# Linear attention in 64-token squares: both squares of a head in one matmul, the query-state product added after the turn

## The chip, the cores and the metric

The kernel runs on the 8 cores of one Trainium2 chip. The cores do not talk to each other; each works on half of one of four sequences. The time of a run is that of the slowest core, in device microseconds (us). A core has five engines with a queue of instructions each: TensorE (PE: matmuls; PEld: the loads of its stationary operand), VectorE (DVE), ScalarE (ACT), GpSimd (POOL) and SyncE (SP, which only issues DMAs here). They wait for each other through semaphores. Matmuls write into PSUM, which has 8 banks of 512 fp32 values per partition.

## What is computed

A six-layer transformer with positive-feature linear attention on x of 4 x 1024 x 128, and then three low-rank-adapted linear pairs with norms. The part that the change touches, per layer:

```
phi(x) = exp(+-(x omega) - |x|^2/2)                        # 16 features for each of 16 heads
scores = where(causal, phi(Q) phi(K)^T, 0)                 # inside a chunk
num = scores V + phi(Q) kv_pre                             # kv_pre: sum of phi(K)^T V over all earlier chunks
den = scores 1 + phi(Q) ks_pre                             # ks_pre: the same sum of phi(K)
a   = num / (den + 1e-6)
h1  = layer_norm(x + a Wo);  x = layer_norm(h1 + relu(h1 W1) W2)
```

The result does not depend on how long a chunk is, since what is not in the masked square comes from the running sum ("the state"). In the code every value row has a ninth element 1, so that num and den come from the same products; a head's 8 values and its 1 lie in a slot of 16.

## The kernel before

A **task** is 256 tokens of one layer (two chunks of 128), and there are 24: 4 per layer. The last layer needs only the keys of its first two tasks (P0, P1), so 22 are worked in full. A core that holds the late half of a sequence has the early half as its first two blocks; the other cores gate those keys to zero. Within a task:

- `logits` (L591) and ACT's exponentials give phi_q, phi_k and `phi_q_by_parity`, in which the features of every other head are zero: an array row group of 32 holds two heads of 16 features, and the two are told apart by that zero (index `par`).
- `scores(t, f)` (L491), one call for each half f of the heads: 8 matmuls of 256 columns and 8 of 128, each on 32 rows and 64 columns of the array, into banks 0 to 3. For a chunk of 128 tokens it makes the two diagonal 64x64 squares and the full square below the diagonal. `mask` (L1382, DVE) multiplies them by 0 or 1 on the way to SBUF, 2 banks at a time, so 4 times per task.
- `attend_chunks` (L520): 32 matmuls of 128 columns, in which 32-column stationary tiles of `v_padded` stand side by side in four column groups of the array; the scores move. The result is by feature (value slots on partitions, tokens along the free axis).
- `attend_state` (L540): 16 matmuls of 128 columns on 32x32 tiles of the array add the query-state product onto it, with the state stationary. ACT copies the sum (`attn_copy`, L1099), `attention_by_token` (L615) turns it with four 128x128 transposes, `divide` (L1389, L1393) divides by den, and `attention_by_feature` (L606) turns it back for `out_projection` (L599).
- `key_values` (L556) makes a chunk's key-value sums, `add_state` (L1455) adds them to the state: four small DVE operations per task.
- `values` (L599, then L1469 on DVE) makes `v_padded`; `first_product`/`first_product_low` (L649, L656) and `second_product` (L669) are W1 and W2; `project` and `project_low` (L568, L573) are the query and key projections. `attention_sum` (L1478), `feed_forward_sum` (L1485), `statistics_1`/`_2` (L1316, L1402, L1410), POOL's reciprocal roots (L1782, L1786) and `normalise_1`/`_2` (L1418, L1430) are the two layer norms. `h1_by_feature` and `x_by_feature` (L606) turn their results for PE.

The work is staged as a software pipeline. `layers(it)`, written once for each engine, runs for `it` from -1 to 18 and says in which order the engine takes the steps of tasks it+1 to it-3; the last tasks are in a list of their own, `end()`. Bank numbers are in two tables, `STEADY` and `END`; a step that claims a bank waits until its last user is read out. The order in each queue is fixed, so an engine that waits for one step holds everything that stands behind it.

## Time and profile before

| | before |
|---|---|
| median of 3 runs (lowest to highest) | 339.47 us (338.87 to 339.53) |
| profiled execution, slowest core, first to last instruction | 337.4 us |
| PE busy | 319.4 us (95%) |
| DVE / ACT / POOL busy | 244.4 / 215.7 / 155.0 us (72 / 64 / 46%) |
| PE in the chain that ended last | 84% |
| granted TensorE clock | 1.00 to 297 us, 0.98 after |

A busy time counts the stretches in which at least one instruction of the engine is under way, so overlapping matmuls count once. The granted clock is the share of the full 2.4 GHz that the throttle lets through. The chain follows the work back from the last instruction. The time of a run is some 2 us above the profiled span.

### The profile page before, as it was taken

How to read it: one execution, taken by the hardware profiler on the slowest of the kernel's cores; microseconds unless marked ns; L12 is line 12 of the kernel's file. 1: busy time of each engine (PE TensorE's matmuls, PEld its weight loads, DVE VectorE, ACT ScalarE, POOL GpSimd, SP SyncE). 2: the span in 40 equal slices, each digit the busy share in tenths (PEclk: the TensorE clock that was granted, in tenths of full speed). 3: DMA queues.
4: the chain of work that ended last, by engine and by line, in shares of the span. 5: the costliest groups of instructions: out<-in, count | busy, mean ns of one | idle time of the engine just before them, and what ended most of it. 6: DMA issues, size and time to landing. Idle time of an engine off the chain costs nothing.

```text
span 337.4 us, 15259 instructions; the slowest of 8 cores (333.4 to 337.4 us)
## 1 busy us (share of the span) xinstructions
PE 319.4 (95%) x6409; PEld 269.1 (80%) x6409; DVE 244.4 (72%) x565; ACT 215.7 (64%) x463; POOL 155.0 (46%) x233
## 2 busy tenths in 40 slices
PE   8978999999999999999999999999999997899993
PEld 7866888788888888888888888888878775668873
DVE  4577678678778778878678878778759557666865
ACT  2535867767876876876776876776864693535340
POOL 3511547525636624735533744543737253035432
PEclk9999999999999999999999999999999999999998
DMA  7202200110200020100120100021700000000000
GB/s 121 103 2 96 67 3 4 33 53 16 67 4 2 33 66 5 65 4 2 35 65 4 65 4 16 22 65 17 208 6 4 0 3 2 4 2 2 1 3 31
DMA packets 4631, 11.00 MB, mean 33 GB/s; under 512 B 652, under 2 KB 2004, under 8 KB 4564
## 3 DMA queue, kind: packets, MB, share of 16 engines
q1 hardware_dynamic: 4032, 9.66, 9.4%
q8 instruction: 52, 0.85, 1.0%
q10 hardware_dynamic: 532, 0.37, 0.9%
q14 instruction: 15, 0.12, 0.1%
HBM read 9.76 MB, written 0.26 MB: 30 GB/s over the span
## 4 chain that ended last, share of the span: by engine, by line
PE 84%; DVE 5%; issue 5%; ACT 4%; POOL 2%; POOLq 0%; DVEq 0%; ACTq 0%
PE banks L520 11%; PE banks L669 11%; PE banks L491 11%; PE banks L591 7%; PE banks L606 7%; PE banks L599 6%; PE banks L649 6%; PE banks L540 4%; PE banks L624 3%; PE banks L568 3%; PE banks L615 3%; PE banks L656 3%; PE banks L556 2%; PE banks L475 2%; PE banks L573 2%
## 5 line engine op out<-in xcount | busy, mean ns | idle before, releaser
L1382 DVE TENSOR_TENSOR scores_masked<-banks,causal 128x1024 f32<-128x1024 f32 x88 | 103.8, 1219 | 24.2 <-PE banks L491 22.4
L1782 POOL TENSOR_TENSOR ln_rstd<-ln_var_eps,minus_half 128x2 f32<-128x2 f32 x22 | 15.5, 705 | 74.7 <-DVE ln_var_eps L1402 74.3
L520 PE MATMUL banks<-scores_masked,v_padded 128*32 128x128 f32 x1408 | 45.3, 274 | 1.6 <-issue 1.2
L669 PE MATMUL banks<-w_ffn,ff_feat 128*128 128x128 f32 x352 | 43.8, 276 | 0.4 <-ACT ff_feat L1138 0.4
L491 PE MATMUL banks<-phi_q_by_parity,phi_k 32*64 32x256 f32 (+1 forms) x1408 | 42.3, 334 | 1.4 <-DVE scores_masked L1382 0.5
L1056 ACT ACTIVATE lines_squares<-banks,b_qk 128x256 f32<-128x256 f32 x92 | 36.1, 474 | 10.4 <-PE banks L573 10.4
L669 PEld LDWEIGHTS banks<-w_ffn,ff_feat 128*128 128x128 f32 x352 | 41.3, 192 | 1.2 <-issue 0.6
L520 PEld LDWEIGHTS banks<-scores_masked,v_padded 128*32 128x32 f32 x1408 | 38.2, 110 | 3.1 <-issue 3.1
L1138 ACT ACTIVATE ff_feat<-banks,tables_by_feature 128x256 f32<-128x256 f32 x88 | 36.7, 479 | 5.5 <-PE banks L656 4.0
L491 PEld LDWEIGHTS banks<-phi_q_by_parity,phi_k 32*64 32x64 f32 x1408 | 27.7, 131 | 12.6 <-issue 4.4
L1073 ACT ACTIVATE phi_q<-banks 128x512 f32<-128x512 f32 x22 | 13.2, 598 | 35.9 <-PE banks L591 35.9
L1066 ACT ACTIVATE phi_q_by_parity<-banks,other_head_bias 128x512 f32<-128x512 f32 x44 | 30.3, 691 | 1.7 <-PE banks L591 1.7
L1786 POOL TENSOR_TENSOR ln_rstd<-ln_var_eps,minus_half 128x2 f32<-128x2 f32 x22 | 15.3, 695 | 33.9 <-DVE ln_var_eps L1410 33.8
L1805 POOL TENSOR_TENSOR x_feat_lo<-x_feat,x_feat_hi 128x256 fp32r<-128x256 f32 x24 | 17.7, 737 | 19.9 <-ACT x_feat L1110 10.1
L649 PE MATMUL banks<-h_feat_hi,w_hi 128*128 128x256 f32 x88 | 26.1, 320 | 0.0
L1455 DVE SCALAR_TENSOR_TENSOR state<-banks,head_parity,state 128x32 f32<-128x32 f32 x84 | 17.2, 246 | 8.4 <-PE banks L556 6.2
L1810 POOL TENSOR_TENSOR h_feat_lo<-h_feat,h_feat_hi 128x256 fp32r<-128x256 f32 x22 | 16.2, 738 | 14.4 <-ACT h_feat L1122 14.4
L649 PE MATMUL banks<-h_feat_hi,w_lo 128*128 128x256 f32 x88 | 22.6, 280 | 0.0
L1430 DVE TENSOR_SCALAR x_normed_cur<-ln_in,ln_stats,ln_rstd 128x128 f32<-128x128 f32 x40 | 12.0, 343 | 13.7 <-POOL ln_rstd L1786 12.9
L1106 ACT ACTIVATE attn_feat<-banks 128x256 f32<-128x256 f32 x22 | 8.5, 385 | 18.9 <-PE banks L606 18.8
L1099 ACT ACTIVATE attn_num_den<-banks,den_eps 128x512 f32<-128x512 f32 x22 | 15.1, 686 | 7.9 <-PE banks L540 6.8
L591 PE MATMUL banks<-lines_squares,w_lines 32*64 32x256 f32 x368 | 17.1, 399 | 3.1 <-DVE scores_masked L1382 1.6
(155 smaller groups left out, 734.2 us busy)
## 6 DMA issues: line engine op xcount, KB each, us to landing
w_ffn<-packed_w_ffn SPq DMA_DIRECT2D x6, 512.0 KB, 4.0
layer_rows<-packed_layer_rows SPq DMA_DIRECT2D x5, 512.0 KB, 3.7
w_attn<-packed_w_attn SPq DMA_DIRECT2D x5, 256.0 KB, 2.6
x_in_tok<-x SPq DMA_DIRECT2D x4, 128.0 KB, 5.9
q_int<-packed_q_int SPq DMA_DIRECT2D x1, 384.0 KB, 5.4
lora_a<-packed_lora_a SPq DMA_DIRECT2D x1, 384.0 KB, 7.6
q_bias_rows<-packed_q_bias SPq DMA_DIRECT2D x1, 384.0 KB, 9.2
layer_rows<-packed_layer_rows SPq DMA_DIRECT2D x1, 320.0 KB, 8.0
```

The lines of the kernel that those rows point to most:

```text
L491: return nc.tensor.matmul(P[where, g, CH * at:CH * at + CH * (halves.stop - halves.start)], k, q.rearrange("p h a i -> p (h a i)"), start= ...
L520: ins = nc.tensor.matmul(attn_bank(f)[to:to + 32, CH * s:CH * s + CH], VP[:, buf, s, 8 * f + 2 * g + par, :], SM[:, f, g, 1 - s, :, par, : ...
L591: ins = nc.tensor.matmul(logit_banks(t, keys)[to:to + 64, f, :], w.rearrange("p h c -> p (h c)"), QS[rg, t % 2, keys, what, :], start=(wha ...
L599: ins = nc.tensor.matmul(chunks(step, t)[:, s, :], feats[:, CH * s:CH * s + CH], w, start=True, stop=True)
L606: ins = nc.tensor.transpose(chunks(step, t)[:, s, :], tok[:, s, :], IDN[:, :])
L649: nc.tensor.matmul(half(step, t, i), w[:, l % 2, 128 * f:128 * f + 128], HFH[:, buf, :], start=(i == 0 and n == 0), stop=False, skip_group ...
L669: ins = nc.tensor.matmul(chunks("W2", t)[:, s, :], Y[:, t % 2, f, CH * s:CH * s + CH], WD[:, l, f, :], start=(first and s == 0 and f == ti ...
L1056: ins = nc.scalar.activation(QS[:, t % 2, n, what, :], half(step, t), function, bias=BQK[:, LAYERS * n + l:LAYERS * n + l + 1], scale=S_X)
L1066: return nc.scalar.activation(QE[:, t % 2, :, par, :].rearrange("p (f q) i -> p f q i", f=2), logit_banks(t, False).rearrange("p f (q i) - ...
L1138: ins = nc.scalar.activation(Y[:, t % 2, f, :], half(step, t, i), ACT.Relu, bias=column("bf1", t // NBLK * FT + f))
L1382: nc.vector.tensor_tensor(SM[:, f, 2 * pair:2 * pair + 2].rearrange("p g s h a i -> p g s (h a i)"), by_chunk_, MASK[:, :, :, :, :].rearra ...
L1805: nc.gpsimd.tensor_tensor(XL[:, t % 2, :], XT[:, t % NBLK, :], XH[:, t % 2, :].bitcast(F32), ALU.subtract).then_inc(xl_ready, 1)
```

## The change

Three things are changed in the attention, and the order of everything is written anew.

1. **Squares of 64 tokens.** Only the diagonal 64x64 squares are scored and masked. What lies below them now comes from the state, which is kept at every 64 tokens: two 64-token halves of a chunk use two halves (slots) of the value columns. A head's two squares (h = 0, 1) lie on the two halves of the partitions, and since `v_padded` holds the values of the first half in the first 16 columns and those of the second in the last 16, one matmul over all 128 partitions does both. Tokens are laid out so that a task's 256 tokens are two chunks of two 64-token halves.
2. **State product by token.** `attend_state` has its operands exchanged: the queries are stationary (64 columns), the state moves (2 heads x 16), and it adds onto the result that is already turned, in banks 0 to 3. `attention_by_token` therefore runs before it, and `divide` after it, from four banks.
3. **State.** `own_sums` keeps a head's own part of the sums, `sums_of_chunks` adds the two halves, `add_state` is one operation per chunk instead of two.

In `layers` of PE the order is now squares, `h1_by_feature`, `keys_by_token`, turn, state product, `x_by_feature`, both parts of W1, `attention_by_feature`, all scores, and `second_product` is split, with its second part at the end. In `end()` the products that prepare the low-rank weights are earlier. The core of the diff:

```diff
-STEADY = [("AVM", 1, (4, 5)), ("HT", 2, (6,)), ("KT", 0, (7,)), ("SC0", 0, (0, 1, 2, 3)), ("XD", 3, (6,)),
+STEADY = [("AVM", 1, (4,)), ("HT", 2, (6,)), ("KT", 0, (5,)), ("T", 1, (0, 1, 2, 3)), ("XD", 3, (6,)),
...
-                    for g in range(4):
-                        product(g, first, 0, slice(0, 2), 1, first)
-                        product(g, second, 1, slice(0, 2), 0, second)
-                    for g in range(4):
-                        product(g, first, 1, slice(0, 1), 0, first)
-                        ins = product(g, second, 0, slice(1, 2), 2, second)
+                    for s in range(CPT):
+                        for g in range(4):
+                            rg = slice(32 * g, 32 * g + 32)
+                            for h in range(2):
+                                at, to = CH * s + HALF * h, CH * (2 * f + s)
+                                ins = nc.tensor.matmul(P[HALF * h:HALF * h + HALF, g, to:to + CH],
+                                                       PK[rg, buf, f, at:at + HALF],
+                                                       QE[rg, buf, 4 * f + 2 * s + h].rearrange("p a i -> p (a i)"),
+                                                       start=True, stop=True, skip_group_check=True)
...
+                def attend_squares(t, part):
+                    if part == 0:
+                        emptied(pe, "VP", t)
+                        claim(pe, "AVM", t)
+                        pe.wait_ge(scores_masked, 2 * nth(t))
+                    for g in (2 * part, 2 * part + 1):
+                        for s in range(CPT):
+                            for n in range(4):
+                                to, (f, par) = CH * g + HALF * s, divmod(n, 2)
+                                ins = nc.tensor.matmul(whole("AVM", t)[32 * n:32 * n + 32, to:to + HALF],
+                                                       VP[:, buf, s, 8 * f + 2 * g + par, :], SM[:, buf, g, f, s, par, :],
+                                                       start=True, stop=True, skip_group_check=True)
...
+                def attend_state(t, h):
+                    pe.wait_ge(state_1 if h else state_0, t + 1)
+                    at_s = ((1 - buf, 1, NEXT), (buf, 0, NEXT)) if h == 0 else ((buf, 0, LATE), (buf, 1, LATE))
+                    for f in range(2):
+                        for g in range(4):
+                            for s, (b, chunk, k) in enumerate(at_s):
+                                ins = nc.tensor.matmul(attended_tokens()[HALF * s:HALF * s + HALF, g, 2 * f:2 * f + 2, slots],
+                                                       PQ[rg, buf, f, at:at + HALF], SF[rg, b, chunk, f, :, k, :],
+                                                       start=False, stop=True, skip_group_check=True)
...
                 def attention_by_token(t):
                     claim(pe, "T", t)
-                    pe.wait_ge(o_copied, nth(t))
-                            ins = nc.tensor.transpose(whole("T", t)[:, at:at + CH], OS[:, f, s, :], IDN[:, :])
+                    emptied(pe, "AVM", t)
+                    for g in range(4):
+                        ins = nc.tensor.transpose(P[:, g, 0:CH], OS[:, g, :], IDN[:, :])
+                    ins.then_inc(o_turned, 1)
...
+                def own_sums(t):
+                    nc.vector.tensor_tensor(KVS[:, :, :, :, :, :].rearrange("p s f a h c -> p (s f) a (h c)"),
+                                            key_sums(t).rearrange("p s f (a x) -> p (s f) a x", a=2),
+                                            PARM[:, :].unsqueeze(1).unsqueeze(3).to_broadcast([128, 2 * CPT, 2, 32]),
+                                            ALU.mult).then_inc(drained[banks_of("KV", t)[0]], 1)
...
+                    for h in range(2):
+                        rows_ = slice(HALF * h, HALF * h + HALF)
+                        ins = nc.vector.tensor_tensor(VP[rows_, t % 2].rearrange("p s n x -> p (s n) x")[:, :, SLOT * h:SLOT * h + DH],
+                                                      chunks("VP", t)[rows_].rearrange("p s (n d) -> p (s n) d", d=DH),
+                                                      BV[rows_, t // NBLK].rearrange("p s (n d) -> p (s n) d", d=DH), ALU.add)
```

On PE, one pass of `layers` began like this before (`L520` squares and lower squares against the values, `L540` state product, `L491` scores, `L615` turn):

```order
L520 MATMUL banks<-scores_masked,v_padded 32x128 x32
L606 MATMUL banks<-identity,h_normed 128x128 x2
L624 MATMUL banks<-identity,phi_k 128x128 x4
L540 MATMUL banks<-phi_q,state 32x128 x16
L491 MATMUL banks<-phi_q_by_parity,phi_k 64x256 x8
L491 MATMUL banks<-phi_q_by_parity,phi_k 64x128 x8
L606 MATMUL banks<-identity,x_normed_cur 128x128 x2
```

and now begins so (the same steps are `L528`, `L550`, `L626`; the two W1 parts follow):

```order
L528 MATMUL banks<-scores_masked,v_padded 32x64 x32
L619 MATMUL banks<-identity,h_normed 128x128 x2
L635 MATMUL banks<-identity,phi_k 128x128 x4
L626 MATMUL banks<-identity,attn_num_den 128x128 x4
L550 MATMUL banks<-state,phi_q 64x2x16 x32
L619 MATMUL banks<-identity,x_normed_cur 128x128 x2
```

The turn has moved ahead of the state product, and the scores, which stood between the state product and the turn of x, are gone from there. Later in the same pass on PE, from the turn of the attention to the end of the pass, there now stands:

```order
L619 MATMUL banks<-identity,attn_tok 128x128 x2
L506 MATMUL banks<-phi_q_by_parity,phi_k 64x128 x32
...
L680 MATMUL banks<-w_ffn,ff_feat 128x128 x4
L612 MATMUL banks<-w_attn,x_feat 128x128 x2
L603 MATMUL banks<-lines_squares,w_lines 64x256 x8
L603 MATMUL banks<-lines_squares,w_squares 64x256 x8
L567 MATMUL banks<-v_padded,phi_k_tok 32x64 x16
L680 MATMUL banks<-w_ffn,ff_feat 128x128 x4
```

The value product (L612 of x_feat) was ahead of the second scores and is now directly ahead of the logits. DVE's pass, from the masks on, was before (a pass ends where `ln_in<-banks,h_bias_tok`, the feed-forward sum, stands):

```order
L1382 TENSOR_TENSOR scores_masked<-banks,causal 128x1024 x2
L1389 RECIPROCAL den<-banks 128x32
L1393 TENSOR_TENSOR attn_tok<-banks,den 128x256
L1469 TENSOR_TENSOR v_padded<-banks,layer_rows 128x16x2x8
L1382 TENSOR_TENSOR scores_masked<-banks,causal 128x1024 x2
L1485 TENSOR_TENSOR ln_in<-banks,h_bias_tok 128x256
L1478 TENSOR_TENSOR ln_in<-banks,x_tok 128x256
```

and is now, from the masks through the whole next pass up to the turn of x (`L1462` own sums, `L1471` sums of the halves, `L1490` state):

```order
L1399 TENSOR_TENSOR scores_masked<-banks,causal 128x1024 x2
L1505 TENSOR_TENSOR v_padded<-banks,layer_rows 64x32x8 x2
L1514 TENSOR_TENSOR ln_in<-banks,x_tok 128x256
L1334 BN_STATS ln_stats<-ln_in 128x6
L1423 TENSOR_SCALAR ln_var_eps<-ln_stats 128x2
L1462 TENSOR_TENSOR key_sums_own<-banks,head_parity 128x256
L1439 TENSOR_SCALAR h_normed<-ln_in,ln_stats,ln_rstd 128x128 x2
L1521 TENSOR_TENSOR ln_in<-banks,h_bias_tok 128x256
L1334 BN_STATS ln_stats<-ln_in 128x6
L1431 TENSOR_SCALAR ln_var_eps<-ln_stats 128x2
L1471 TENSOR_TENSOR key_sums_own<-key_sums_own 128x8x16
L1490 TENSOR_TENSOR state<-key_sums_own,state 128x128 x2
L1451 TENSOR_SCALAR x_normed_cur<-ln_in,ln_stats,ln_rstd 128x128 x2
```

Two of the four masks are gone, the values have become two operations on 64 partitions each and stand behind the masks, and the feed-forward sum has moved behind the first norm.

## Rows read from the trace of the kernel before

**Rows 1.** Windows: busy us (instructions) by engine, clock, DMA, in four stretches

```profile
core 6: us, PE busy (x) PEld busy (x) DVE busy (x) ACT busy (x) POOL busy (x), PEclk, DMA share, GB/s
0.00:35.13 35.13, 29.89 (x479) 24.82 (x480) 22.33 (x48) 15.82 (x35) 11.64 (x32) 1.00 0.30 78
35.13:246.69 211.56, 210.12 (x4720) 178.84 (x4707) 162.68 (x354) 154.74 (x333) 109.22 (x155) 1.00 0.13 37
246.69:297.12 50.43, 46.19 (x975) 37.06 (x962) 34.01 (x79) 31.11 (x65) 18.50 (x25) 1.00 0.01 3
297.12:337.40 40.28, 33.23 (x284) 28.41 (x284) 25.35 (x86) 14.04 (x32) 15.69 (x22) 0.98 0.03 8
```

**Rows 2.** Timeline, PE, one task: start us, duration us, engine, line, operation

```profile
183.99 1.95 PE L520 MATMUL banks<-scores_masked,v_padded 128*32 128x128 f32 x64
...
185.87 0.44 PE L606 MATMUL banks<-identity,h_normed 128*128 128x128 f32 x2
...
186.15 0.60 PE L624 MATMUL banks<-identity,phi_k 128*128 128x128 f32 x4
...
186.68 0.67 PE L540 MATMUL banks<-phi_q,state 32*32 32x128 f32 x32
...
187.27 0.91 PE L491 MATMUL banks<-phi_q_by_parity,phi_k 32*64 32x256 f32 x32
...
188.11 0.44 PE L606 MATMUL banks<-identity,x_normed_cur 128*128 128x128 f32 x2
...
188.31 0.36 PE L649 MATMUL banks<-h_feat_hi,w_hi 128*128 128x256 f32 x1
...
189.11 0.60 PE L615 MATMUL banks<-identity,attn_num_den 128*128 128x128 f32 x4
...
191.82 0.37 PE L568 MATMUL banks<-x_feat_hi,w_qk_hi 128*128 128x256 f32 x1
...
192.61 1.95 PE L669 MATMUL banks<-w_ffn,ff_feat 128*128 128x128 f32 x16
...
194.39 0.61 PE L599 MATMUL banks<-w_attn,attn_feat 128*128 128x128 f32 x4
...
194.93 0.23 PEld L591 LDWEIGHTS banks<-lines_squares,w_lines 32*64 32x64 f32 x16
194.93 0.69 PE L591 MATMUL banks<-lines_squares,w_lines 32*64 32x256 f32 x16
...
195.98 0.46 PE L556 MATMUL banks<-v_padded,phi_k_tok 128*32 128x32 f32 x32
...
196.27 0.98 PE L520 MATMUL banks<-scores_masked,v_padded 128*32 128x128 f32 x28
```

**Rows 3.** Timeline, DVE, the same task

```profile
185.06 0.59 DVE L1418 TENSOR_SCALAR h_normed<-ln_in,ln_stats,ln_rstd 128x128 f32<-128x128 f32 x2
...
185.56 0.43 DVE L1316 BATCH_NORM_STATS2 ln_stats<-ln_in 128x6 f32<-128x256 f32 x1
...
186.03 0.17 DVE L1410 TENSOR_SCALAR ln_var_eps<-ln_stats 128x2 f32<-128x2 f32 x1
...
187.00 0.60 DVE L1430 TENSOR_SCALAR x_normed_cur<-ln_in,ln_stats,ln_rstd 128x128 f32<-128x128 f32 x2 [0.80 <-POOL ln_rstd L1786]
...
188.29 2.36 DVE L1382 TENSOR_TENSOR scores_masked<-banks,causal 128x1024 f32<-128x1024 f32 x2 [0.69 <-PE banks L491]
...
191.29 0.41 DVE L1469 TENSOR_TENSOR v_padded<-banks,layer_rows 128x256 f32<-128x256 f32 x1
...
195.04 0.42 DVE L1478 TENSOR_TENSOR ln_in<-banks,x_tok 128x256 f32<-128x256 f32 x1
...
195.96 0.17 DVE L1402 TENSOR_SCALAR ln_var_eps<-ln_stats 128x2 f32<-128x2 f32 x1
```

**Rows 4.** Timeline, PE, the first scores and the logits behind them

```profile
15.37 1.01 PE L491 MATMUL banks<-phi_q_by_parity,phi_k 32*64 32x256 f32 x32 [0.36 <-ACT phi_q L1073]
...
22.54 0.69 PE L591 MATMUL banks<-lines_squares,w_lines 32*64 32x256 f32 x16 [1.20 <-DVE scores_masked L1382]
```

**Rows 5.** Timeline, PE, the longest stop inside the steady stretch

```profile
160.52 1.07 PE L520 MATMUL banks<-scores_masked,v_padded 128*32 128x128 f32 x30 [0.54 <-issue]
```

More of the change, by code:

```diff
@@ L66 @@
 FOR_ALL, FOR_INPUTS = ("KP", "LQK", "KT", "VP", "KV"), ("XD",)
[L67 removed]
+KEYS_BANK = 2
 START_BANK, TABLES_BANK = 2, 4
@@ L275, in sandwich @@
         GF = QS[:, 0]
+        LBT, WR, WM = (WA[:, l, 0:2 * D].rearrange("p (n d) -> p n d", n=2) for l in range(3))
         P = ctx.enter_context(nc.psum_tensor("banks", [128, 8, 512], F32))
```

790 lines of the change are left out of this document (388 added, 402 removed).

## The prediction

> **What bounds the kernel now.** I read the windows first, then the timeline of PE through one task, then DVE's beside it. The windows [rows 1] show four stretches: a start of 35.1 us, 17 passes of the pipeline in 211.56 us, the handwritten end of 50.4 us and a tail of 40.3 us. In the 17 passes PE is busy for 210.12 of 211.56 us at clock 1.00: nothing but PE's own work sets their time. One pass is the distance between two first matmuls of L520, 196.27 - 183.99 = 12.28 us [rows 2]; the mean is 211.56/17 = 12.44, because now and then PE stops inside L520 (the longest [rows 5]; 17 x 0.16 = 2.7 us in all). DVE has 162.68/17 = 9.6 us of work in a pass and finds slack everywhere. So the question is what PE's pass costs after the change, and whether a wait appears where there was none.
>
> **PE's own sum.** A step costs the distance to the next step's start [rows 2]. The profile counts two instructions for each fp32 matmul.
> - Squares: 64 instructions of 128 columns took 185.87 - 183.99 = 1.88 us, in sixteen rounds of four column groups, 0.11 us a round and 0.1 for starting and ending. Now the same 64 have 64 columns: 16 x 0.056 + 0.15 = 1.05 us. That a round can be so short is shown by L556, whose 32 instructions of 32 columns with the same shape of weights took 196.27 - 195.98 = 0.29 us, eight rounds of at most 0.036. Gain 0.83.
> - Scores: two calls of 0.84 us (188.11 - 187.27). Each has 2 rounds of 256 and 2 of 128 columns over eight tiles; 768 columns at 0.833 ns are 0.64, so starting and ending cost 0.20. Now both calls stand together: 8 rounds of 128 columns are 0.85, plus 0.19 once, 1.04. Gain 0.64.
> - Key sums: 32 instructions of 64 instead of 32 columns, 0.29 to 0.49. Loss 0.20.
> - State product: before 32 instructions in 187.27 - 186.68 = 0.59 us. Now 64, of 32 columns, with 64 columns of queries to load for each. No row has this shape. From below: eight rounds at L556's 0.03 plus 0.19, 0.43. From above: 64 at L520's pace of 0.029 us an instruction, 1.9. I take 0.6, because sixteen loads of that very shape (32*64) are through in 0.23 us, their latency included [rows 2], about 0.05 us for each round of eight; 8 x 0.05 + 0.19.
> - Order: the turn and the copy of keys side by side, scores between steps of another shape, the two projections parted: each change of shape costs 0.08 to 0.11 more or less; net +0.1.
>
> Sum 12.28 - 0.83 - 0.64 + 0.20 + 0.01 + 0.1 = 11.1 us per pass.
>
> A rule of the Trainium skill speaks against the squares (TensorEngine Tiling (Array Packing), section Performance Considerations: a matmul carries about 60 cycles of overhead, so one with a free dimension of 1 takes as long as one with 60, and a dimension that is already small should not be split further). Read as a price for each instruction, 25 ns, it would make squares and state product 1.6 us each and the pass 12.7. L556's 9 ns an instruction is against that reading.
>
> **The loop that I think sets the pass.** The new order ties PE and DVE into a ring. PE's value product now stands directly ahead of the logits; behind it DVE does, in order: values, attention sum, statistics, [POOL root] own sums, first norm, feed-forward sum, statistics, sums of halves, two state additions, second norm; the second norm feeds PE's turn of x, and all of PE's work from there to the next value product stands behind that.
>
> DVE's part, counted from the start of the logits [rows 3]:
> - 0.15 until the product can be read (the mask began 188.29 - 188.11 = 0.18 after the step behind the scores);
> - values, 2 x 0.41 = 0.82: each half has 256 elements a partition, as the one operation had, and fewer partitions save nothing. This has no row; from below 0.41, from above 0.92;
> - attention sum and statistics up to the variance, 195.96 - 195.04 = 0.92;
> - variance to POOL and back to the norm, 187.00 - 186.03 = 0.97; own sums (256 elements, 0.42) fit into it;
> - first norm 185.56 - 185.06 = 0.50; feed-forward sum and statistics 0.92; variance 0.20;
> - sums of halves and the first addition, 128 elements each and each waiting for the one before: 0.33 each, from the 0.34 of a 128-element norm (from below 0.22, from above 0.47, a 256-element operation with its handover); second addition 0.25 until the norm may start (POOL's root is back by then);
> - second norm 0.60 and 0.06 to PE.
>
> Sum 0.15 + 0.82 + 0.92 + 0.97 + 0.50 + 0.92 + 0.20 + 0.66 + 0.25 + 0.66 = 6.05 us. PE's part [rows 2]: turn of x 0.20; W1 twice 0.80 (189.11 - 188.31) less 0.08; turn of the attention 0.31; scores 1.04; projections 0.79 (192.61 - 191.82) plus 0.08 for parting them; output product 0.44; half of W2 0.89 (1.78/2); value product 0.54. Together 5.81. **Ring: 11.86 us per pass**, 0.75 more than PE's own sum; PE idles that long, mostly at the turn of x.
>
> Other waits stay behind this one. The turn of the attention follows the squares by 0.9 (handover 0.2, ACT's copy 0.69) where PE has 0.7 of other work; it ends 4.9 into the ring, when the first state addition is ready too (5.1), and the state product ends at 5.7, ahead of 6.05. Divide (reciprocal 0.35 and two multiplications) ends 7.1 and is wanted at 7.8. The masks (2.36 [rows 3], 4 in a pass before) end 0.4 ahead of the value product's end; were the scores later, the masks would be next.
>
> 17 x (12.44 - 11.86) = 9.9 us. The stops inside L520 [rows 5] now fall ahead of a wait and are mostly covered; I leave 0.6 uncovered: **-9.3**.
>
> **Start.** The first scores begin at 15.37, wait for the exponentials, and the logits behind them waited for four masks until 22.54 [rows 4]. Now there are two, 2.36 us behind scores that end near 16.5: logits at 19.2, key sums 0.2 longer, so 3.1 us earlier. The next pass, full of waits for the same masks, gives some 0.8 (bounds 0 and 2). **-3.9.**
>
> **End and tail.** In the 50.4 us PE is busy for 46.2 [rows 1]. It has 3.5 squares (3.5 x 0.83), 3 scores (3 x 0.64) and 5 key sums (-1.0): 3.8 less; DVE has six masks of 1.2 less. I take **-4** (0 to -8, as the order is new). In the tail half a square step (0.4), the state product no longer ahead of the copy (0.2), and low-rank weights that are now prepared earlier: **-2** (0 to -4).
>
> Sum against the profiled execution: 337.4 - 9.3 - 3.9 - 4 - 2 = 318.2 us. The median of the runs stands 2.1 us above the profiled span, so **320 us**.
>
> **Rivals.**
> - *PE's own sum sets the pass* (11.2). For: each of DVE's handovers is short, and a few of them may overlap more than I count. Against: ten steps would each have to be 0.07 shorter. 17 x 1.24 = 21.1 instead of 9.3: 308 us. 0.15.
> - *The ring is longer*: two half-partition operations or a late POOL (its roots stand behind 1.5 us pieces of other work) add 0.4 to 0.9 to 6.05. Every 0.1 costs 1.7 us: 327 to 335. 0.17. Beside it, the Trainium skill (VectorE: DVE Perf Modes, section Two Vector instructions with no wait between them) says that an operation starting in another quadrant of partitions than the last waits for it to finish; the sum holds full durations there already.
> - *Small matmuls are paced by instruction, not by column* (slower). If squares and state product keep L520's 0.029 us for each of 64 instructions, they cost 1.9 us each: PE's pass is 11.1 + 0.85 + 1.3 = 13.25, 17 x 0.81 = +13.8, the start gains 2.5, end and tail nothing: 351 us. It decides from 1.5 us more in a pass than I count (the end then gains nothing), of 2.15 possible. Against it stands L556 at 0.009. 0.06.
> - *The two effects cancel*, a ring near 13 with the gains of start and end: 339. 0.02.
>
> **How the numbers follow.** My forecast, 313 to 326, has 0.60. The rivals have 0.15, 0.17, 0.06 and 0.02. The range takes in most of the first rival and of the second: 308 to 331. A measurement tells about 0.2% (0.7 us) from no change. Faster 0.92, within 0.2% 0.02, slower 0.06.
>
> **What would show it.** Steps: squares 1.0 to 1.1 us, both scores 1.0 to 1.1, key sums 0.5, state product 0.5 to 0.8. Ring: every pass 11.7 to 12.0, PE waiting 0.3 to 0.7 for `x_normed_cur` and 0.2 for `attn_num_den`, none for the masks. Logits of the second task near 19.2. I am wrong if a square step takes over 1.5, if PE does not wait in the pass (then the first rival), or if DVE's way from the values to the second norm takes over 6.5.

## The result: 343.6 us, slower, and the profile after

The changed kernel takes 343.6 us (median of four runs, 341.5 to 345.3) against 339.2 us: a ratio of 1.0136, 95% interval 1.0091 to 1.0182. 320 us were predicted. The slowest core of the profiled execution:

```profile
span 339.8 us, 16541 instructions; the slowest of 8 cores (335.7 to 339.8 us)
## 1 busy us (share of the span) xinstructions
PE 306.3 (90%) x7095; PEld 261.2 (77%) x7095; DVE 219.5 (65%) x567; ACT 213.8 (63%) x463; POOL 154.7 (46%) x225
...
## 4 chain that ended last, share of the span: by engine, by line
PE 64%; DVE 14%; issue 10%; POOL 7%; ACT 4%; POOLq 0%; DVEq 0%; ACTq 0%
```

"issue" is time in which an engine stands still and the profile shows nobody that it waits for; it will matter. The four stretches of [rows 1], here on core 2:

```profile
core 2: us, PE busy (x) PEld busy (x) DVE busy (x) ACT busy (x) POOL busy (x), PEclk, DMA share, GB/s
0.00:31.53 31.53, 24.05 (x494) 19.45 (x498) 18.86 (x48) 16.09 (x35) 11.24 (x25) 1.00 0.31 87
31.53:245.64 214.11, 206.25 (x5258) 176.88 (x5247) 142.02 (x354) 154.19 (x335) 107.96 (x152) 0.99 0.12 37
245.64:296.62 50.98, 43.89 (x1054) 36.79 (x1053) 32.50 (x80) 29.80 (x63) 19.79 (x26) 0.97 0.01 3
296.62:339.80 43.18, 32.07 (x307) 28.05 (x306) 26.16 (x86) 13.68 (x32) 15.70 (x22) 0.93 0.02 7
```

PE has 3.9 us less work in the 17 passes, but was idle for 1.4 us before (core 6) and is now for 7.9 (core 2), and the clock column is under 1.00 in three stretches. One core is one sample, so from here on I use the mean of all eight, cut at the first squares of the second task, of the eighteenth (16 passes later) and of the last one (O1). "Idle" counts PE's gaps over 60 ns, without the wait of 1.6 us ahead of its first matmul; "half" is the number of stretches at half clock on the eight cores together, the last 8 us of the kernel left out (nearly all are 3.4 us long).

| kernel | start | 16 passes | end | tail | idle: start, passes, end, tail | half |
|---|---|---|---|---|---|---|
| before | 33.6 | 198.7 | 60.4 | 42.4 | 4.0, 1.4, 3.6, 3.1 | 0 |
| after | 32.0 | 198.7 | 62.2 | 44.8 | 5.6, 6.0, 7.6, 6.8 | 14 |

So the mean core is 2.6 us longer: 1.6 won at the start, nothing in the passes, 1.8 and 2.4 lost in end and tail. The time is that of the slowest core, and the cores now differ more: over the four runs it stood 3.6 us above their mean, over 35 runs of the kernel before, made beside e9 to e12, 1.6. So of the 4.4 us some 2.6 are in the mean core, and the rest is about that wider spread.

**A pass with no disturbance** takes 12.06 us (156.14 to 168.20), which is also the sum of its steps' medians over the 128 passes of the eight cores; that sum is meant below by "the undisturbed pass". Before it was 12.29. The mean pass was 12.42 before and is 12.42 now: so 0.13 us of it was disturbance before, and 0.36 is now. Beside [rows 2]:

```profile
156.14 1.10 PE L528 MATMUL banks<-scores_masked,v_padded 128*32 128x64 f32 x64
157.18 0.44 PE L619 MATMUL banks<-identity,h_normed 128*128 128x128 f32 x2
157.45 0.60 PE L635 MATMUL banks<-identity,phi_k 128*128 128x128 f32 x4
158.15 0.63 PE L626 MATMUL banks<-identity,attn_num_den 128*128 128x128 f32 x4
158.71 0.86 PE L550 MATMUL banks<-state,phi_q 32*64 32x32 f32 x64
159.50 0.44 PE L619 MATMUL banks<-identity,x_normed_cur 128*128 128x128 f32 x2
...
161.51 1.21 PE L506 MATMUL banks<-phi_q_by_parity,phi_k 32*64 32x128 f32 x64
162.64 0.39 PE L580 MATMUL banks<-x_feat_hi,w_qk_hi 128*128 128x256 f32 x1
...
165.47 0.69 PE L603 MATMUL banks<-lines_squares,w_lines 32*64 32x256 f32 x16
...
166.53 0.65 PE L567 MATMUL banks<-v_padded,phi_k_tok 128*32 128x64 f32 x32
167.11 1.16 PE L680 MATMUL banks<-w_ffn,ff_feat 128*128 128x128 f32 x8
168.20 0.49 PE L528 MATMUL banks<-scores_masked,v_padded 128*32 128x64 f32 x20
```

Squares 157.18 - 156.14 = 1.04 us, scores 1.13, key sums 0.58, state product 0.79, the half of W2 ahead of the squares 1.09 (its other half 0.89). No wait stands behind x_normed_cur (L619 at 159.50): DVE had finished it before (beside [rows 3]):

```profile
158.57 0.60 DVE L1451 TENSOR_SCALAR x_normed_cur<-ln_in,ln_stats,ln_rstd 128x128 f32<-128x128 f32 x2
```

**Three things that the trace of before did not have** (there PE stopped for nobody only inside the squares). First, 36 of the 128 passes have a state step of 1.15 instead of 0.79 us. In all of them one of the two operations of DVE's second norm meets POOL's h_feat_lo, as here: 1.06 us for the pair instead of 0.60, and PE waits. The meeting alone is not enough. The 36 long operations (0.78 to 0.88 us instead of 0.34) are those beside which POOL's began between 0.02 us before and 0.07 us after their own start. Beside 112 others it began 0.08 us or more after theirs, and none of them took over 0.35 us; neither did the 88 of the kernel before, where it began 0.18 us or more after.

```profile
146.22 1.06 DVE L1451 TENSOR_SCALAR x_normed_cur<-ln_in,ln_stats,ln_rstd 128x128 f32<-128x128 f32 x2
```

```profile
146.47 0.73 POOL L1855 TENSOR_TENSOR h_feat_lo<-h_feat,h_feat_hi 128x256 fp32r<-128x256 f32 x1 [0.29 <-ACT h_feat L1140]
```

```profile
147.34 0.44 PE L619 MATMUL banks<-identity,x_normed_cur 128*128 128x128 f32 x2 [0.29 <-DVE x_normed_cur L1451]
```

Second, stops of PE inside the scores that wait for nobody. The longest of this core:

```profile
173.94 0.65 PE L506 MATMUL banks<-phi_q_by_parity,phi_k 32*64 32x128 f32 x18
176.49 1.42 PE L506 MATMUL banks<-phi_q_by_parity,phi_k 32*64 32x128 f32 x44 [1.91 <-issue]
```

What the DMA queues moved in the 6.8 us up to then, and in the 1.1 us behind it:

```profile
## 3 DMA queue, kind: packets, MB, share of 16 engines
q1 hardware_dynamic: 141, 0.52, 24.8%
issues: line engine op xcount, KB each, median us to landing
w_ffn<-packed_w_ffn SPq DMA_DIRECT2D x1, 512.0 KB, 6.0
```

```profile
q8 instruction: 1, 0.02, 5.3%
q1 hardware_dynamic: 2, 0.00, 2.6%
```

Between 167.4 and 174.2 us no block of instructions came, only a weight load (it ran from 171.8 to 174.3); the 16 KB block that PE needed came at 174.3, and PE went on 1.3 us after its end. Otherwise a block comes every 3 to 7 us in the passes; there are 57 in the span (52 before, and 47 in e5 below, which has some 60 PE and as many PEld instructions less in each task and is otherwise the same: so the blocks are PE's). In the passes of the eight cores there are 36 such stops of over 0.15 us, 15.8 us in all, most of them 1.2 to 1.6 us behind the end of a block. The 21 with a load under way just ahead of the block make 12.7 us of it. Before there were 26, 10.2 us, all in the squares and none beside a load.

Third, the clock. Each of the 14 stretches begins in or up to 2 us behind a stop of PE of over 0.5 us, in a pass, in the end or in the tail. Not every such stop is followed by one. The tail's on this core (two windows, and the rows around them):

```profile
314.40:316.60 2.20, 0.00 (x0) 0.00 (x0) 2.10 (x9) 0.00 (x0) 1.40 (x3) 1.00 0.00 0
316.60:320.00 3.40, 2.95 (x11) 2.61 (x12) 2.01 (x8) 0.75 (x2) 1.52 (x2) 0.51 0.00 0
```

```profile
317.05 1.22 PE L813 MATMUL banks<-identity,x_tok 128*128 128x128 f32 x4 [2.69 <-DVE x_tok L1614]
318.07 1.06 PE L824 MATMUL banks<-q_bias_rows,identity 128*128 128x256 f32 x2
```

PE waits 2.69 us for x_tok where before it had the low-rank weights to do, and its next steps take 1.2 and 1.1 us at 1.2 GHz instead of 0.7 and 0.6. The stop of 2.7 us stands on all eight cores; on five the clock fell in it or 1.5 us behind it, on cores 1, 3 and 5 it stayed at 1.00. From that matmul on the tail takes 21.8 to 21.9 us on these three and 22.4 to 23.5 on the five. Ahead of that x_tok stands a second meeting of DVE and POOL: the output additions took 1.53 us for two (0.61 before), since POOL's h_bias_tok of O1 now runs just there.

```profile
310.06 1.53 DVE L1599 SCALAR_TENSOR_TENSOR x_tok<-phi_k_tok,ln_rstd,layer_rows 128x128 f32<-128x128 f32 x2 [0.39 <-POOL ln_rstd L1831]
```

```profile
309.92 0.72 POOL L1864 TENSOR_TENSOR h_bias_tok<-h_normed,layer_rows 128x256 f32<-128x256 f32 x1
310.72 0.72 POOL L1866 TENSOR_TENSOR h_bias_tok<-h_bias_tok,layer_rows 128x256 f32<-128x256 f32 x1
```

### The profile page after: what moved, and what is told of

It is laid out like the page before. It is cut to its first block, busy times and chain, and to the rows that moved or that the text cites. A ratio compares the mean times of both kernels' runs of the same rounds, so it can differ in the third digit from the quotient of the medians.

```text
span 339.8 us, 16541 instructions; the slowest of 8 cores (335.7 to 339.8 us)
## 1 busy us (share of the span) xinstructions
PE 306.3 (90%) x7095; PEld 261.2 (77%) x7095; DVE 219.5 (65%) x567; ACT 213.8 (63%) x463; POOL 154.7 (46%) x225
## 4 chain that ended last, share of the span: by engine, by line
PE 64%; DVE 14%; issue 10%; POOL 7%; ACT 4%; POOLq 0%; DVEq 0%; ACTq 0%
PE banks L680 9%; PE banks L506 7%; PE banks L603 6%; PE banks L612 6%; PE banks L660 5%; PE banks L619 5%; PE banks L528 4%; PE banks L580 4%; PE banks L550 4%; PE banks L667 3%; PE banks L626 3%; PE banks L567 2%; PE banks L635 2%; DVE ln_stats L1334 2%; POOL ln_rstd L1827 2%
## 5 line engine op out<-in xcount | busy, mean ns | idle before, releaser
L1399 DVE TENSOR_TENSOR scores_masked<-banks,causal 128x1024 f32<-128x1024 f32 x44 | 51.8, 1220 | 48.8 <-PE banks L506 48.8
L680 PE MATMUL banks<-w_ffn,ff_feat 128*128 128x128 f32 x352 | 48.1, 281 | 0.0
L506 PE MATMUL banks<-phi_q_by_parity,phi_k 32*64 32x128 f32 x1408 | 27.8, 282 | 4.3 <-issue 1.9
L506 PEld LDWEIGHTS banks<-phi_q_by_parity,phi_k 32*64 32x64 f32 x1408 | 22.1, 132 | 8.4 <-issue 5.2
L1505 DVE TENSOR_TENSOR v_padded<-banks,layer_rows 64x256 f32<-64x256 f32 x48 | 20.2, 421 | 11.8 <-PE banks L612 11.5
L528 PE MATMUL banks<-scores_masked,v_padded 128*32 128x64 f32 x1408 | 26.1, 223 | 0.5 <-issue 0.5
L528 PEld LDWEIGHTS banks<-scores_masked,v_padded 128*32 128x32 f32 x1408 | 21.8, 111 | 4.2 <-issue 1.8
L1439 DVE TENSOR_SCALAR h_normed<-ln_in,ln_stats,ln_rstd 128x128 f32<-128x128 f32 x44 | 14.1, 362 | 10.3 <-POOL ln_rstd L1827 10.1
L1334 DVE BATCH_NORM_STATS2 ln_stats<-ln_in 128x6 f32<-128x256 f32 x44 | 19.0, 433 | 1.4
L550 PEld LDWEIGHTS banks<-state,phi_q 32*64 32x64 f32 x1328 | 16.1, 131 | 3.7 <-issue 3.5
```

The costliest lines, as they stand in the source:

```text
L506: ins = nc.tensor.matmul(P[HALF * h:HALF * h + HALF, g, to:to + CH], PK[rg, buf, f, at:at + HALF], QE[rg, buf, 4 * f + 2 * s + h].rearrang ...
L528: ins = nc.tensor.matmul(whole("AVM", t)[32 * n:32 * n + 32, to:to + HALF], VP[:, buf, s, 8 * f + 2 * g + par, :], SM[:, buf, g, f, s, par ...
L550: ins = nc.tensor.matmul(attended_tokens()[HALF * s:HALF * s + HALF, g, 2 * f:2 * f + 2, slots], PQ[rg, buf, f, at:at + HALF], SF[rg, b, c ...
L680: ins = nc.tensor.matmul(chunks("W2", t)[:, s, :], Y[:, t % 2, f, CH * s:CH * s + CH], WD[:, l, f, :], start=(first and s == 0 and f == ti ...
L1334: return nc.vector.bn_stats(to.rearrange("p s k -> p (s k)"), src.rearrange("p s e -> p e s"))
L1399: nc.vector.tensor_tensor(SM[:, t % 2, own].rearrange("p g f s a i -> p g (f s a) i"), P[:, own, :].rearrange("p g (n i) -> p g n i", i=HALF),
```

## Experiments

### What sets the undisturbed pass: the ring, or PE's own sum

e5: attend_state keeps only two of a task's 32 products (four of 64 instructions), one for each signal; most of the state's share is missing from the result.

```diff
+                                if f or g or s: continue
                                 ins = nc.tensor.matmul(attended_tokens()[...
```

> The changed kernel with all but one or two of the 64 state products of a task left out (the output lacks the state's share); every wait and signal stays. It tells what sets an undisturbed pass, 12.05 us in the changed kernel (the sum of the steps' medians). Theory A (PE's own sum): the step falls from 0.79 to about 0.1 us, and the pass by 0.65, to 11.4. Theory B (the ring of PE and DVE, as predicted): DVE's part from the start of the logits to the second norm is 6.08 us and stays; PE waits for x_normed_cur instead, the step shrinks by less than 0.2 and the pass to 11.9 or more. Under both, fewer instructions: PE fetches fewer 16 KB blocks and stops less.

Median pass 11.83 us (sum of the steps' medians 11.82). PE waits for DVE at the turn of x, which it did not with the product in place (core 1):

```profile
83.39 0.41 PE L551 MATMUL banks<-state,phi_q 32*64 32x32 f32 x4
83.93 0.44 PE L620 MATMUL banks<-identity,x_normed_cur 128*128 128x128 f32 x2
```

The step is 0.54 us long for four instructions, 0.13 of it behind their end. So a ring of PE and DVE is there at 11.83 us (11.86 were predicted), but neither theory had the pass: PE's own sum stands above the ring.

e6: one of the two value additions; half of the values are missing.

```diff
-                    for h in range(2):
+                    for h in range(1):
                         rows_ = slice(HALF * h, HALF * h + HALF)
```

> The changed kernel with only one of the two half-partition additions that put the values in place (the output lacks one half of the tokens' values). It takes 0.41 us out of DVE's part of the ring and nothing out of PE's work. Theory A (PE's own sum sets the pass): 12.05 us stay. Theory B (the ring): PE's waits ahead of the turn of x go, and the pass falls by up to 0.4, as far as PE's sum lets it: 11.7 to 11.9.

The undisturbed pass is 12.06 us, as in the changed kernel: with 0.41 us less on DVE's way nothing moves. Theory A. (No norm meets h_feat_lo any more: none of 128 state steps is over 0.9 us.)

e14: both cuts together.

> The changed kernel without the state products and with one of the two value additions (both leave out part of the result). Without the state products alone the undisturbed pass fell from 12.05 to 11.83 us, PE waiting some 0.35 for x_normed_cur; without the half of the values alone it stayed at 12.06. Theory A (at 11.83 the ring of PE and DVE sets the pass, and 11.86 was predicted for it): with both, DVE's part is 0.41 shorter, the wait goes and the pass falls to 11.4 or 11.5. Rival B (another wait of PE, for ACT's copy or the masks, sets the 11.83): it stays between 11.75 and 11.85.

Median 11.70, neither number. The state step is now 0.35 us and x_normed_cur is there in time (core 5, rows at 81.97 and 82.32, no wait between):

```profile
81.97 0.41 PE L551 MATMUL banks<-state,phi_q 32*64 32x32 f32 x4
82.32 0.43 PE L620 MATMUL banks<-identity,x_normed_cur 128*128 128x128 f32 x2
```

What went, 0.13 us, was the ring; what stays is PE's sum again. Four instructions of another tile shape between two steps of full shape still cost 0.35 us, so leaving the product out shortens its step by 0.44 and not by 0.65 (0.08 of it comes back in a low part of W1, so the pass wins 0.36).

e7: both halves of W2 ahead of the value product, as before the change.

```diff
                         second_product(it - 2, "W1b", (2, 3))
+                        second_product(it - 2, "W1a", (0, 1))
                     if any_task(it + 1):
                         values(it + 1)
...
-                    if full_task(it - 2):
-                        second_product(it - 2, "W1a", (0, 1))
```

> The changed kernel with the second half of the second product (0.89 us of PE) standing directly behind the first, ahead of the value product, where the kernel before had both, instead of last in the pass. PE's work is the same. Theory A (PE's own sum): the pass changes by less than 0.2 us; it may gain 0.2, as the squares no longer follow a step of another tile shape directly. Theory B (the ring): the part of PE's work that lies between the turn of x and the logits grows by 0.89 and DVE's part stays at 6.08, so the pass goes from 12.05 to 12.8 or 12.9 and PE waits 0.9 more for x_normed_cur.

Median 13.18 us, mean 13.6, the whole 362 us: theory B, and more than its 12.9, as PE now waits for the first norm too (core 3, 45 to 99 us):

```profile
engine line waited for: us in total, times, longest us
PE banks L619 <- DVE h_normed L1438: 4.0, 4, 1.0
PE banks L619 <- DVE x_normed_cur L1450: 2.8, 4, 1.4
```

Splitting W2 is thus what makes the new order work. It has its price: undivided, W2 took 1.78 and the key sums 0.47 us; divided, 0.89 + 1.09 and 0.58, which is 0.31 us more for the same matmuls in smaller groups of one shape.

### DVE against POOL

e1 holds POOL's h_feat_lo back until the norm is done.

```diff
+                    if full_task(it - 3) and feeds(it - 3):
+                        pool.wait_ge(norm_2, nth(it - 3))
                     if full_task(it - 2):
                         h1_lo(it - 2)
```

> The changed kernel with one wait more: in a pass POOL starts h_feat_lo of one task only after DVE has finished the second norm (x_normed_cur) of the task before. Theory A (DVE and POOL hold each other up): in the changed kernel the second norm's last operation takes 0.74 to 0.87 us instead of 0.34 in 36 of the 128 passes of the eight cores, just where h_feat_lo starts, and PE waits 0.36 us more for it. With the two apart no norm is over 0.40 us, no state step is over 0.9 us, and the 16 passes take 197.1 us instead of 198.7 in the mean of the cores; the whole 1.6 us less (342.0). Rival B (the long norms come from the order of DVE's own work or from memory traffic): they stay, about 36 of 128, and the passes take 198.7 or more. Rival C: POOL is then late, h_feat_lo ends 0.7 us after the norm and the low part of the first product waits: 0.1 us more in every pass, 200.3.

The meeting is gone (0 of 128 state steps over 0.9 us).

The mechanism of A holds, its price is not seen: the 16 passes take 199.2 us, the whole 342.7 (1.0081, 1.0054 to 1.0109). The state steps gave back 0.10 us a pass in the mean, and squares and scores took 0.06 and 0.08 more. But e2, e3 and e13, which change nothing in the passes, needed 199.7, 199.6 and 199.1 us for them in their profiled executions, the changed kernel 198.7: a gain of 1.6 us is hardly more than that spread. That later fetches took the place of the waits is not shown.

e2 puts h_bias_tok of O1 back to where it was.

```diff
                     layer_rstd_1(O1)
+                    h1_tokens(O1)
                     h1_lo(O1)
                     layer_rstd_2(O0)
-                    h1_tokens(O1)
```

> The changed kernel with POOL's h_bias_tok of the last task moved back to where it stood in the kernel before, right behind the first root of that task. Theory A: in the changed kernel its 1.5 us stand beside DVE's two output additions (x_tok, 1.53 us instead of 0.61), ahead of everything in the tail. Apart they take 0.61 us; PE's wait at the first h_feat falls from 2.7 to 1.8 us, the tail from 44.8 to 43.9 us in the mean of the cores; if the shorter stop also keeps the clock at 1.00 there, to 42.6. Rival B: the pair is slow for another reason (its operands were just written) and stays at 1.5, the tail at 44.8. Passes and end unchanged.

```profile
312.61 0.61 DVE L1599 SCALAR_TENSOR_TENSOR x_tok<-phi_k_tok,ln_rstd,layer_rows 128x128 f32<-128x128 f32 x2 [0.40 <-POOL ln_rstd L1831]
...
318.69 0.71 PE L813 MATMUL banks<-identity,x_tok 128*128 128x128 f32 x4 [1.78 <-DVE x_tok L1614]
```

Theory A (rows of core 7): pair 0.61, wait 1.78, and h_feat takes 0.7 us, since behind that wait the clock is 1.00 on all eight cores; tail 43.1 us, 1.65 less. The whole 342.6 (1.0096, 1.0059 to 1.0133).

e4 does the reverse to the kernel before (row of core 7).

> The kernel before with only POOL's h_bias_tok of the last task moved behind the second root of the task ahead, as the change does it. Theory A (the clash of DVE's output additions with POOL's 1.5 us is worth 0.9 us by itself): the pair of x_tok additions takes 1.5 instead of 0.61 us and the tail 43.3 instead of 42.4 us; the whole 340.1. Rival B: the pair stays 0.61, the whole within 0.2 us of 339.2.

```profile
308.50 1.54 DVE L1560 SCALAR_TENSOR_TENSOR x_tok<-phi_k_tok,ln_rstd,layer_rows 128x128 f32<-128x128 f32 x2 [0.39 <-POOL ln_rstd L1786]
```

1.54 us, tail 43.4 (+0.9), the whole 1.0026 (1.0001 to 1.0050) with everything else as it was: one moved POOL operation, shown in both kernels. With e1, the traces show that POOL's operation holds DVE's up when it begins ahead of it or at nearly the same time, and not when it begins 0.08 us or more behind it. The Trainium skill (SBUF — State Buffer, section Who interferes with whom) has a reason: DVE's second pair of ports is shared with POOL, and whichever instruction issues first gets that pair for its whole length while the other waits. The 36 long norm operations and the 112 short ones agree with it but for the 0.07 us by which POOL's start may still come second in the profile; the runs show times and no ports.

### PE's instructions against the weight loads

e8 loads all the weights of layers 1 to 5 in one go.

```diff
+                after_state(0)
                 for l in range(1, LAYERS):
-                    after_state(max(NBLK * l - 5, 0))
                     sp.dma_start(WA[:, l], w_attn[l]).then_inc(qk_in[l], 16)
-                    after_state(NBLK * l - 4)
...
```

> The changed kernel with the weights and rows of layers 1 to 5 (6.4 MB) loaded in one go from the first state on, instead of 0.25 to 0.5 MB at a time beside the passes. Theory A (PE's stops in the scores and squares with no one to wait for are its instruction stream standing behind a weight load: on one core no block of instructions came between 166.4 and 174.3 us, where a load ran from 171.8 to 174.3, and PE stood still 1.91 us until 176.5): from the time the loads are through (about 55 us) no fetch is late, the stops over 0.15 us in the scores go (14.9 us on the eight cores before, of which some 8 after 55 us) and the mean of the later passes falls from 12.4 to about 12.2; the passes beside the loads get longer instead. Rival B (the stops come from PE's own pace, more instructions in a stretch than a fetch brings): they stay where they are, with no load near.

Beside the loads PE starves (core 1, waits from 33 to 60 us):

```profile
PE banks L548 <- issue: 3.3, 1, 3.3
PE banks L504 <- issue: 2.0, 1, 2.0
```

The first two passes take 30.5 to 34.6 us instead of 25 to 26.7 (6.9 more in the mean), and the start is 1.1 longer; that is more than is won later: 347.7 us (1.0276, 1.0254 to 1.0298). From 56 us on the stops in the scores are gone. What the score steps take beyond their median of 1.14 us and another 0.15, in sum on the eight cores, is 0.5 us against 6.2 in the changed kernel, and the passes' mean is 12.18 instead of 12.36. Theory A, to the number.

e9 spreads them instead: ten pieces of 128 KB for each of layers 2 to 5; layer 1 keeps its whole loads.

```diff
+                    for n, (t, k) in enumerate(((7, 1), (7, 2), (6, 0), (6, 2), (5, 0), (5, 1), (5, 2), (4, 0), (4, 1), (4, 2))):
+                        at_point(NBLK * l - t, k)
...
+                            sp.dma_start(WA[:, l, 2 * D * n:2 * D * n + 2 * D], w_attn[l, :, 2 * D * n:2 * D * n + 2 * D]) \
```

> The changed kernel with the loads of layers 2 to 5 in ten pieces of 128 KB each, at points of the passes that lie some 4 us apart, instead of three loads of 256 to 512 KB. Theory A (a block of PE's instructions waits behind a weight load): no load is long enough to make a block late, so the stops of over 0.15 us in the scores of the passes from 56 us on (6 to 15 us on the eight cores in the runs so far) fall to under 1.5, as they did with all the loads ahead (0.5), and the mean of these passes falls from 12.36 or 12.43 to 12.2. The squares still stop a little (a block's own latency), as without loads. The clashes of DVE and POOL stay, about 35 of 112 passes. The whole 341.5. Rival B (more loads, more places to meet one): stops stay above 5 us in sum, 343 or more.

340.3 us (1.0046, 1.0023 to 1.0069), passes 197.2. Better by 0.9% than the changed kernel's ratio, with intervals that do not touch, but the same sum for the scores is 4.2 us and not 1.5, the later passes' mean 12.26 and not 12.2. Pieces still meet blocks: 20 stops of over 0.15 us have a load under way ahead of the block (21 in the changed kernel), but they make 8.0 us instead of 12.7.

e12: the same pieces in the kernel before.

> The kernel before with its weights in the same pieces. Its PE stops only in the squares, 0.3 to 0.6 us every fourth pass, 1.3 us after a block of instructions has come and mostly with no load near. Theory A (before, a fetch was never late by a load, since a pass of 12.4 us has fewer instructions in a stretch): nothing to gain, the passes 198.7 within 0.5, the whole within 0.7 us of 339.2. Rival B (the loads cost it as well): passes 197.5 or less, the whole 338.

339.5 us, 1.0013 (0.9989 to 1.0038): nothing to gain, passes 199.9, if anything longer. Its scores never stopped. So the sensitivity to weight loads came with the change.

### The clock, the end, and all together

e3 puts 24 filler matmuls ahead of the first h_feat.

```diff
+                    bank_free(1, 2)
+                    keep_warm(24, 6)
                     h_feat(0)
```

> The changed kernel with 24 matmuls of the identity (into a bank that is free) ahead of the first h_feat, where PE waits 2.7 us. Theory A (part of the tail is the clock: it is granted at half for some 3.4 us from 1.7 us after that stop began): PE is busy until about 1.3 us longer, clock 1.00 through the tail, h_feat 0.7 instead of 1.2 us, the bias rows 0.5 instead of 0.85; the tail 43.6 us instead of 44.8. Rival B: the chain behind the stop is DVE's and ACT's, PE's slower matmuls are covered: clock 1.00, tail 44.6 to 44.8. If 24 are too many they delay h_feat: then h_feat starts behind them with no wait, and the tail grows.

The fillers were too many: 24 of them take 5.5 us, not 2.7 (a 128-column fp32 matmul is two instructions of 0.115 us). They delayed h_feat by 2.3 us in the mean and the tail grew by 1.5, to 46.3 (whole 1.0223): from h_feat on it took 21.7 us instead of 22.5, with the full clock on all cores. So 0.8 came back, which speaks for A and against B, but the delay was larger, and the run does not show what fillers that fit would win.

e10: pieces, early h_bias_tok, and fillers that fit: 7 ahead of the first h_feat and 5 ahead of the turn of O0's attention.

```diff
                     key_values(O1, 0)
+                    for _ in range(5):
+                        nc.tensor.matmul(P[:, 5, 256:384], IDN[:, :], IDN[:, :], start=True, stop=True)
                     attention_by_token(O0)
```

> The weights in pieces, POOL's h_bias_tok of the last task early, and filler matmuls of the identity where PE waits: 5 ahead of the turn of O0's attention (1.4 us of waiting) and 7 ahead of the first h_feat (1.8 us). Theory A (a stop of over 1.3 us of PE is followed by some 3.4 us of half clock, and that is part of what end and tail lost): the clock is 1.00 in both places; the end from the squares of the first of the last five tasks to those of O1 falls from 62.2 to 61.2, the tail stays at 43.1 or falls to 42.9 (it had no half clock left there with POOL's work early). The whole 340. Rival B (the fillers only stand in the way, and PE's speed there is covered): end and tail as without them, 62.2 and 43.1, the whole 341.

End 61.3 us, near what A said; the kernels whose end is unchanged (the changed one, e1, e2, e3, e8, e9) had 62.0 to 62.9. Tail 43.3, so the fillers there win nothing over e2's 43.1. Six stretches at half clock instead of 14: the ones behind the 1.4 us stop of O0's turn are gone, but on four cores one now begins some 5 us later, behind stops of 0.9 and 0.7 us. The whole 339.3 (1.0031, 0.9998 to 1.0063).

e11 adds e1's wait.

> The last one with POOL's h_feat_lo held back until DVE's second norm is through as well: all that was found to stand against the change taken away together. If the three causes (late instruction blocks behind loads, the clash of DVE and POOL, the clock after stops) are what keeps the passes from their undisturbed 12.06 us, the mean pass is 12.10 to 12.15 and the 16 passes take 194 us (198.7 in the changed kernel), the whole 337.5, under the 339.2 of the kernel before. If holding POOL back only moves the time to the squares, as it did alone (their mean went from 1.14 to 1.20 us), it stays at 12.2 and 339.5, no faster than before.

Passes 196.3, end 61.4, tail 43.0 in the profiled execution, which was one of the fastest. Over all the fast runs the mean of the cores is 334.0 us, 1.5 under that of the kernel before beside it (335.5). Still 339.4 us and 1.0006 (0.9979 to 1.0033), not 337.5: the slowest core stands 3.4 us above the mean, 1.6 before, and it decides.

The mean pass is 12.27, not 12.15; the undisturbed one is 12.06, so 3.3 us a core are left over the 16 passes. Of these 1.2 lie in the first pass, beside the loads of layer 1, which are still whole: a wait of 0.5 us for the first norm, and stops in the scores. The other fifteen have a mean of 12.20, 0.14 above the undisturbed one, about as much as in the kernel before (0.13).

e13: the masks of L3, O0 and O1 on 8 of 64 columns.

```diff
+                    w = 8 if t >= L3 else HALF
```

> The changed kernel with the masks of the last tasks (L3, O0, O1) on 8 of their 64 columns (the output is wrong there), so that a mask takes some 0.25 instead of 1.2 us; nothing else is touched, and passes and tail are as they were. Theory A (the end got longer since the turned attention now needs the four banks that the masks still read, so PE waits for masks where it did not before): the waits of 1.4 us at the turn of O0 and 0.8 us at the logits of O1 go, the end falls from 62.2 to 60 us or less. Rival B (the end waits for exponentials and norms, as the order there leaves nothing to fill them): the masks' waits only change their name, to the exponentials and the copy that come just behind, and the end falls by less than 0.8 us.

End 61.2 us, 1.0 less than in the changed kernel and 0.8 less than the shortest end of the unchanged ones, between the two theories. The waits for masks go (1.4 at the turn of O0's attention, 0.8 at the logits of O1), and a stop of 0.9 us with nobody to wait for appears in the key sums behind. What is left in the end on core 1:

```profile
PE banks L619 <- DVE x_normed_cur L1452: 1.6, 1, 1.6
PE banks L506 <- ACT phi_q_by_parity L1084: 1.1, 2, 0.6
PE banks L567 <- issue: 0.9, 1, 0.9
PE banks L626 <- ACT attn_num_den L1117: 0.9, 1, 0.9
```

The masks are one part of the end's loss. That the rest is the new order's lack of other work is argued from these rows; no run moved it.

## Why the prediction was wrong, by its own steps

The forecast missed by some 9 us in the passes, 5.8 in the end, 4.4 in the tail and 2.3 in the start.

- **Squares** (1.05): 1.03 to 1.04. Right, and the rival of a price per instruction is out.
- **State product** (0.6): 0.79. The range from 0.43 to 1.9 held it; the value was taken from the speed of loads. **Scores** (1.04): 1.13. **Key sums** (0.49): 0.58. **Order** (+0.1): 0.3, which is what the undisturbed pass leaves when the four steps above and the two waits below are taken out; the parting of W2 is 0.20 of it (e7). The four misses make 0.19 + 0.09 + 0.09 + 0.2 = 0.57, and PE's own sum 11.67 instead of 11.1.
- **The ring** (11.86): 11.83 where it shows (e5). Its size was right; that it sets the pass was wrong. PE's sum, 11.67, plus its waits for ACT's copy (0.25) and for the end of the masks behind the value product (0.14) is 12.06, above it. The two waits are estimates from steps: 0.69 us for the four transposes of the copy of keys against 0.44 at the pace of W2 (16 instructions of 128 columns in 1.78), and 0.68 for the value product against 0.54 in e7, where the masks are long done. The first failing step is the comparison 11.1 < 11.86: the likeliest case and its first rival changed places. That alone is 17 x 0.2 = 3.4 us.
- **"The stops inside L520 now fall ahead of a wait and are mostly covered"** (0.6 us left): wrong, and the largest miss in the passes. With no wait to cover them they stay, they reach the scores when a weight load is in the way (e8), and the state steps add the DVE-POOL meeting (e1). Undisturbed, 16 passes would win 16 x (12.42 - 12.06) = 5.8 us (some 2 of it the stops that the kernel before had itself); meetings, fetches, half clock and a first pass that is 1.4 us too long took just that back, and that the two sums are equal is chance.
- **Start** (-3.9): -1.6 in the mean. The slowest core of before, which I read, was a late starter (35.13 us to the second squares, the others 32.8 to 33.8). And the logits behind the first masks came 0.7 us earlier on core 1 (20.24 to 19.54) and 2.0 on core 6 (22.54 to 20.50), not 3.1: the scores ahead of them now begin 1.1 us later on core 6, behind 0.8 and 1.0 us of waiting for exponentials.
- **End** (-4): +1.8. PE's work fell by 2.2, its idle time grew by 4. Masks and turned results now use the same four banks (waits of 1.0 us, e13), and the clock that falls behind the stops some 0.7 to 0.9 (e10 against e9 and the changed kernel); the two overlap, since the stop at O0's turn is a wait for masks. The rest is open.
- **Tail** (-2): +2.4. The work moved out of it had been filling a wait: with POOL's operation back in its place and the clock up, core 2 of e2 comes to the first h_feat after 20.7 us of the tail, the kernel before after 20.6, so nothing is won. 0.9 is POOL's moved operation (e2, e4). Most of the rest is the clock: 0.7 from h_feat on (22.5 us in the mean, 21.8 at full clock), and about as much ahead of it (22.3 in the mean, 21.7 on core 7, which had no half clock there).
- The metric takes the slowest of eight cores, and the prediction put nothing there. Over the four runs the slowest stood 3.6 us above the mean, before 1.6. That is what stops that differ from core to core would do; which core was slowest changed from run to run in both kernels.

## What to carry to other kernels

When work is taken off a saturated engine, first ask what the saturation was hiding: its idle gaps, instruction fetches and clock. Small matmuls cost little time each but need as many instructions, so a kernel made of them lives off its instruction stream and should keep bulk loads short and spread. And list which operations of DVE and POOL will newly start side by side; moving one POOL operation was worth 0.9 us in either kernel.

## What the runs showed of the hardware

- A norm operation of 0.34 us on DVE takes 0.78 to 0.88 when a POOL operation of 0.73 us starts between 0.02 us before and 0.07 us after it, and 0.34 when POOL's starts 0.08 us or more after it; a pair of DVE's output additions goes from 0.61 to 1.53 beside two of POOL's.
- PE's instructions come in 16 KB blocks. A 512 KB load ahead of one let PE stand still 1.9 us, 6.4 MB of loads 2.5 to 4.4 us at once, by core.
- With a stop of 2.7 us in the tail the granted clock fell to 0.5 in it or behind it on five of eight cores, for 3.4 us on four of them and 6.8 on one, and stayed 1.00 on three; with one of 1.8 at the same place it stayed 1.00 on all eight.
- Four instructions on 32*64 tiles between two full-array steps take 0.35 us, sixty-four take 0.79.
